# Attention scores from three fp32r products instead of one fp32 product, with the parts made on GpSimd and another order on VectorE

### Which function is being tuned?

```python
q = split_heads(h @ Wq.T + bq)          # 8 heads of 32 features
k = split_heads(h @ Wk.T + bk)
v = split_heads(h @ Wv.T + bv)
scores = jnp.einsum('bhqd,bhkd->bhqk', q, k) / np.sqrt(32)
scores = jnp.where(adj == 0, -jnp.inf, scores)
attn = jax.nn.softmax(scores, axis=-1)
out = jnp.einsum('bhqk,bhkd->bhqd', attn, v)
x = layernorm(h + out @ Wo.T + bo)      # heads joined again
```

### What does the change do?

q and k are still copied out of PSUM with their bias (ScalarE and VectorE), now into one buffer each instead of two. GpSimd makes a high fp32r part and a low remainder of each, and the scores are three products of those parts, accumulated in PSUM, with the four heads inside each product. GpSimd's output remainder moves ahead of its normalization. On ScalarE the exponentials of head 4 move ahead of the high part of the output. On VectorE the even copies, the copy of k, the maxima, the output's division and the remainder of the next x change places.

```diff
+                def split(g, n, whole, parts):
+                    pool.wait_ge(S["k_ready" if n else "q_ready"], g.count(1, 1))
+                    wait(pool, S["scores_ps"], g.count(2))
+                    part(pool)
+                    nc.gpsimd.tensor_scalar(parts[HIGH][:].rearrange("p t n -> p (t n)"),
+                                            whole[:].rearrange("p t n -> p (t n)"), 1.0, 1.0, ALU.mult, ALU.mult
+                                            ).then_inc(S["qk_parts"], 1)
+                    pool.wait_ge(S["qk_parts"], g.count(4, 2 * n + 1))
+                    part(pool)
+                    nc.gpsimd.tensor_tensor(parts[LOW][:].rearrange("p t n -> p (t n)"),
+                                            whole[:].rearrange("p t n -> p (t n)"),
+                                            parts[HIGH][:].bitcast(F32).rearrange("p t n -> p (t n)"),
+                                            ALU.subtract).then_inc(S["qk_parts"], 1)
...
                     if g.has(-2):
                         self.pool_rstd(pool, g + -2)
+                    if g.has(1):
+                        split(g + 1, 0, q_sb, q_parts)
+                        split(g + 1, 1, k_sb, k_parts)
+                    if g.has(-1) and not g.is_number(B):
+                        o_low(g + -1)
                     if g.has(-2) and not g.is_number(B + 1):
                         self.pool_normalize(pool, g + -2)
-                    if g.has(-1) and not g.is_number(B):
-                        o_low(g + -1)
...
                     if ot == 0:
-                        pe.wait_ge(S["q_ready"], g.count(1, 1))
-                        pe.wait_ge(S["k_ready"], g.count(1, 1))
+                        pe.wait_ge(S["qk_parts"], g.count(4, 4))
...
-                        for a in range(HG):
-                            last = nc.tensor.matmul(ps[:, BANK_S + a, qt * N:(qt + 1) * N],
-                                                    q_sb[head, g.par, ot, qt * P:(qt + 1) * P],
-                                                    k_sb[head, g.par, ot, :], start=True, stop=True)
+                        for i, (b, c) in enumerate(((HIGH, HIGH), (HIGH, LOW), (LOW, HIGH))):
+                            for a in range(HG):
+                                last = nc.tensor.matmul(ps[:, BANK_S + a, qt * N:(qt + 1) * N],
+                                                        q_parts[b][head, ot, qt * P:(qt + 1) * P],
+                                                        k_parts[c][head, ot, :], start=(i == 0), stop=(i == 2))
...
 # ScalarE, step
                         exps(g, 3)
+                        exps(g, 4)
                     if before:
                         o_high(g + -1)
                     if now:
-                        exps(g, 4)
                         pt_odd(g, 3)
...
 # VectorE: order of one step before and after (conditions left out)
-  masked_max 2, 3; y_sum(g-2); pt_even 0; stats(g-2); normalize_o(g-1); masked_max 4; pt_even 2;
-  masked_max 5, 6, 7; k_copy(g+1); pt_even 4; xt_low(g+2); masked_max(g+1) 0; pt_even 6; recip_sums; masked_max(g+1) 1
+  y_sum(g-2); masked_max 2; pt_even 0; masked_max 3; stats(g-2); masked_max 4; pt_even 2; normalize_o(g-1);
+  k_copy(g+1); masked_max 5, 6; pt_even 4; masked_max 7; masked_max(g+1) 0; pt_even 6; xt_low(g+2); masked_max(g+1) 1; recip_sums
```

More of the change, by code:

```diff
@@ L137, in graph_layers_kernel @@
         mj_low = sb("mj_low", [P, 2, DT, N], F32R)
-        q_sb = sb("q_sb", [P, 2, DT, N])
-        k_sb = sb("k_sb", [P, 2, DT, N])
+        q_sb = sb("q_sb", [P, DT, N])
+        k_sb = sb("k_sb", [P, DT, N])
+        q_parts = [sb(f"q_{p}", [P, DT, N], F32R) for p in "hl"]
+        k_parts = [sb(f"k_{p}", [P, DT, N], F32R) for p in "hl"]
         v_sb = sb("v_sb", [P, 2, NT, D])
@@ L630, in __init__ @@
                 super().__init__(L, ["q_ps", "k_ps", "v_ps", "q_ready", "k_ready", "v_ready",
+                                     "qk_parts",
                                      "scores_ps", "max_ready", "exp_ready",
@@ L735, in scores @@
                     if ot == 0:
-                        pe.wait_ge(S["q_ready"], g.count(1, 1))
-                        pe.wait_ge(S["k_ready"], g.count(1, 1))
+                        pe.wait_ge(S["qk_parts"], g.count(4, 4))
                     wait(pe, S["max_ready"], g.count(H, ot * HG))
                     for qt in range(NT):
-                        for a in range(HG):
-                            head = slice(a * DH, (a + 1) * DH)
-                            last = nc.tensor.matmul(ps[:, BANK_S + a, qt * N:(qt + 1) * N],
-                                                    q_sb[head, g.par, ot, qt * P:(qt + 1) * P],
-                                                    k_sb[head, g.par, ot, :], start=True, stop=True)
+                        for i, (b, c) in enumerate(((HIGH, HIGH), (HIGH, LOW), (LOW, HIGH))):
+                            for a in range(HG):
+                                head = slice(a * DH, (a + 1) * DH)
+                                last = nc.tensor.matmul(ps[:, BANK_S + a, qt * N:(qt + 1) * N],
+                                                        q_parts[b][head, ot, qt * P:(qt + 1) * P],
+                                                        k_parts[c][head, ot, :], start=(i == 0), stop=(i == 2))
                     last.then_inc(S["scores_ps"], 1)
@@ L875, in q_copy @@
                     act.wait_ge(S["q_ps"], g.count(1, 1))
-                    wait(act, S["scores_ps"], g.count(2, -2))
+                    wait(act, S["qk_parts"], g.count(4, -2))
                     for ot in range(DT):
-                        last = nc.scalar.activation(q_sb[:, g.par, ot, :], ps[:, BANK_X, ot * N:(ot + 1) * N],
+                        last = nc.scalar.activation(q_sb[:, ot, :], ps[:, BANK_X, ot * N:(ot + 1) * N],
                                                     ACT.Identity, bias=bias_q[self.L][:, ot:ot + 1])
@@ L961, in k_copy @@
                     dve.wait_ge(S["k_ps"], g.count(1, 1))
-                    wait(dve, S["scores_ps"], g.count(2, -2))
+                    wait(dve, S["qk_parts"], g.count(4))
                     for ot in range(DT):
-                        last = nc.vector.tensor_scalar(k_sb[:, g.par, ot, :], ps[:, BANK_PROJ, ot * N:(ot + 1) * N],
+                        last = nc.vector.tensor_scalar(k_sb[:, ot, :], ps[:, BANK_PROJ, ot * N:(ot + 1) * N],
                                                        bias_k[self.L][:, ot:ot + 1], None, ALU.add)
@@ L1030, in step @@
                         masked_max(g, 1)
-                    if now:
-                        masked_max(g, 2)
-                        masked_max(g, 3)
                     if g.has(-2):
@@ L1036, in step @@
                     if now:
+                        masked_max(g, 2)
                         pt_even(g, 0)
+                        masked_max(g, 3)
                     if g.has(-2):
@@ L1041, in step @@
                         last_normalize(g + -2)
+                    if now:
+                        masked_max(g, 4)
+                        pt_even(g, 2)
                     if before:
@@ L1045, in step @@
                         last_o_low(g + -1)
[L1046 to L1051, removed]
                     if after:
@@ L1054, in step @@
                     if now:
+                        masked_max(g, 5)
+                        masked_max(g, 6)
                         pt_even(g, 4)
-                    if g.has(2):
-                        self.dve_xt_low(dve, g + 2)
+                        masked_max(g, 7)
                     if after and not g.is_number(-1):
@@ L1061, in step @@
                         pt_even(g, 6)
-                        recip_sums(g)
+                    if g.has(2):
+                        self.dve_xt_low(dve, g + 2)
                     if after and not g.is_number(-1):
                         masked_max(g + 1, 1)
+                    if now:
+                        recip_sums(g)
                 return step
```

### What does the profiler show before the change?

One profiled execution on the slowest core, in us unless ns is written; L12 is line 12 of the kernel. 1 busy time (PEld: TensorE's weight loads), 2 busy tenths in 40 slices (PEclk: granted clock), 3 DMA queues, 4 the chain that ended last, 5 costly groups with the idle time before them and its releaser, 6 DMA issues.

```text
span 1336.8 us, 39989 instructions
## 1 busy us (share of the span) xinstructions
PE 1299.2 (97%) x11984; PEld 1098.1 (82%) x11984; DVE 1041.3 (78%) x3847; ACT 1053.0 (79%) x3187; POOL 580.3 (43%) x906
## 2 busy tenths in 40 slices
PE   7999999999999999999899999899999999999996
PEld 6888878888888888888689888788888888888885
DVE  5788867787878787777789998587877778777875
ACT  3444458888888888888767877688888888888885
POOL 3455523454445444544423333244445444544443
PEclk9999999999999999999999999999999999999999
DMA  4233310100010101010022222101010101010000
GB/s 147 98 116 115 102 72 25 41 36 37 31 39 31 39 31 39 31 39 25 34 96 108 97 109 88 49 26 41 33 39 31 39 31 38 33 39 31 32 25 33
DMA packets 50745, 71.84 MB, mean 54 GB/s; under 512 B 6000, under 2 KB 26096, under 8 KB 50672
## 3 DMA queue, kind: packets, MB, share of 16 engines
q1 hardware_dynamic: 50672, 70.93, 14.9%
HBM read 12.20 MB, written 8.39 MB: 15 GB/s over the span
## 4 chain that ended last, share of the span: by engine, by line
PE 84%; DVE 7%; issue 4%; ACT 2%; DMA 1%; DVEq 1%; POOL 1%; SPq 0%; POOLq 0%; ACTq 0%
PE ps L243 38%; PE ps L762 19%; PE ps L742 10%; PE ps L779 9%; PE ps L411 3%; PE ps L798 2%; PE ps L1145 2%; DVE stats L442 1%; DVE probs L1227 1%; DVE probs_t L1284 1%; ACT probs L897 1%; DVE probs_t L1238 1%; DMA x_res<-in_L_gnn_Wo 0%; DVE mean_var L450 0%; DMA x_in<-x_res 0%
## 5 line engine op out<-in xcount | busy, mean ns | idle before, releaser
L897 ACT ACTIVATE probs<-probs,neg_max 128x256 f32<-128x256 f32 x1024 | 509.5, 502 | 32.4 <-DVE neg_max L977 32.2
L977 DVE CUSTOM_DVE_ANT_0 probs<-ps,mask 128x256 f32<-128x256 f32 x1024 | 367.9, 416 | 8.8 <-PE ps L742 8.4
L762 PE MATMUL ps<-ident,probs 128*128 128x128 f32 x2048 | 321.7, 280 | 10.3 <-ACT probs L897 6.0
L762 PEld LDWEIGHTS ps<-ident,probs 128*128 128x128 f32 x2048 | 224.6, 140 | 107.6 <-issue 61.2
L672 POOL TENSOR_SCALAR recip_rep<-recip,defined 128x256 f32<-128x256 f32 x128 | 59.5, 475 | 371.0 <-DVE recip L992 371.0
L907 ACT ACTIVATE probs_t<-ps 128x512 f32<-128x512 f32 x256 | 153.0, 598 | 78.8 <-PE ps L762 78.8
L897 ACT ACTIVATION_READ_ACCUMULATOR probs<-probs,neg_max 128x1 f32 x1024 | 197.4, 193 | 0.0
L987 DVE COPY probs_t<-ps 128x512 f32<-128x512 f32 x256 | 175.6, 686 | 8.3 <-PE ps L762 6.2
L424 DVE TENSOR_TENSOR xt_l<-ps,xt_h 128x512 fp32r<-128x512 f32 x96 | 66.1, 689 | 134.9 <-ACT xt_h L419 134.9
L457 POOL TENSOR_SCALAR var_eps<-mean_var 128x2 f32<-128x2 f32 x128 | 24.5, 191 | 309.1 <-DVE mean_var L450 309.1
L469 POOL TENSOR_SCALAR y_out<-y_sb,mean_var,rstd 128x256 f32<-128x256 f32 x124 | 150.8, 1221 | 16.2 <-POOL rstd L461 16.2
(11 more groups left out here) (185 smaller groups left out, 3418.3 us busy)
## 6 DMA issues: line engine op xcount, KB each, us to landing
x_res<-y_out SPq DMA_DIRECT2D x96, 256.0 KB, 2.3
x_in<-x_res SPq DMA_DIRECT2D x96, 256.0 KB, 2.3
x_in<-in_x SPq DMA_DIRECT2D x32, 256.0 KB, 2.7
out_y<-y_out SPq DMA_DIRECT2D x32, 256.0 KB, 2.1
x_res<-in_L_gnn_W SPq DMA_DIRECT2D x3, 256.0 KB, 4.9
x_res<-in_L_gnn_Wq SPq DMA_DIRECT2D x2, 256.0 KB, 4.9
x_res<-in_L_gnn_Wk SPq DMA_DIRECT2D x2, 256.0 KB, 5.2
x_res<-in_L_gnn_Wv SPq DMA_DIRECT2D x2, 256.0 KB, 5.4
```

The costliest lines, as they stand in the source:

```text
L762: last = nc.tensor.transpose(ps[:, bank, kt * N + qt * P:kt * N + (qt + 1) * P], probs[:, h, qt, kt * P:(kt + 1) * P], ident[:])
L897: last = nc.scalar.activation(probs[:, h, qt, :], probs[:, h, qt, :], ACT.Exp, bias=neg_max[:, g.par, j:j + 1], scale=-1.0, accum_out=sums ...
L977: last = nc.vector.tensor_tensor_reduce(probs[:, h, qt, :], ps[:, BANK_S + h % HG, qt * N:(qt + 1) * N], mask[:, qt, :], -SCALE, HIGHEST, ...
```

### How long did it take before?

| what | value |
|---|---|
| median of 3 runs | 1339.58 us (1339.39 to 1341.69) |
| profiled execution, its own time | 1339.07 us |
| its span | 1336.8 us |
| busy PE / DVE / ACT / POOL | 1299.2 / 1041.3 / 1053.0 / 580.3 us |
| share of the chain that ended last: PE | 84% |
| score matmuls, PE busy | 146.7 us, 2048 records |
| granted TensorE clock, mean | 0.997 |

### What was expected?

The prediction took TensorE, busy for all of 200 us of attention, as the bound. Shorter score groups save 0.4 us per graph, 26 us over 64 graphs; 3 us given back leaves 23, so 1317 us, range 1285 to 1352.

### Faster or slower?

The kernel now needs 0.73% less time.

The changed kernel takes 1329.99 us (median of 4 runs, 1329.33 to 1332.55) against 1340.0 us for the kernel before in the same comparison: a ratio of 0.9927, with an interval of 0.991 to 0.9944. That is 10 us less; the prediction had 23 less. The sign was right; the gain was less than half of the forecast.

The account below looks back on a forecast made before the run.

Parts of the forecast that it names:

- The score products: Attention scores on TensorE: 24 fp32r matmuls in about 0.87 us per group against 1.08, 26 us less in all.
- the 0.15 us that the prediction put behind them: End of each score group on TensorE: a drain of some 0.15 us after six rounds of about 0.72.
- The give-back: Later maxima of head 5 and remainder of x ahead of q's projection: 0.05 us per graph, 3 us back.
- The path through GpSimd: From k's end through its copy and a split of about 2.5 us to the scores: fits, under 1 us over.
- What the order is worth: New engine orders in attention: k's copy comes earlier; little change expected where transposes already wait on copies.
- a path through GpSimd that comes 0.5 us late: Rival: k's copy, split and output remainder late in each of 64 graphs, no matmul gain, 1370 us; chance of slower 0.29.
- twice the smaller one: GpSimd's two scalings of 512 columns: about 0.95 us each, at twice the 475 ns.

### Why the size of the gain was wrong

**The score products: nearly right.** The prediction took 0.87 us for a group of 24 fp32r matmuls in place of 1.08 us for eight fp32 ones. It measured 0.91: six rounds of four heads with their starts 0.116 us apart, then 0.33 us to the next weight load. 128 groups at 0.163 us less are 20.9 us, where 26 were put down. The rounds were sized right; the 0.15 us that the prediction put behind them, which it took from no measurement, were 0.21. So four heads do run side by side in fp32r, and a weight load and a matmul every 0.03 us is kept up. The Trainium skill's "TensorEngine Tiling (Array Packing)", section "Tiling Modes", says that different tiles can load weights and multiply in parallel. This trace agrees: four weight loads stand within 0.19 us, and the next four start 0.116 us after them.

**The give-back: the term that failed.** The prediction said that the low remainder of x now follows a copy of VectorE's right ahead of the projection of q, and took 0.05 us per graph, 3 us in all, for that and for the later maxima of head 5. It saw the place, but gave it a price that was worked out from no row. It measured 0.16 us in each step of TensorE that doesn't end with the jump back of the engines' loop (the loop holds two steps, and 20 of the 64 steps end with the jump). The reason, and the main cause of the shortfall: the new order on VectorE makes the projection of q wait. Behind the score group of the next graph, VectorE takes the maxima of head 0 (0.70 us to the next start), copies head 6's transposed probabilities (copy 6, 0.60) and then makes the remainder of x (0.68), and q starts 0.11 us behind its end, as in all 38 steps without the jump. From the end of the scores that was 2.40 us in one step (405.33 to 407.73), where TensorE had the same work between them done in 2.25 us before (289.17 to 291.42). Three runs bear it out. With the remainder cut to 32 of 512 columns, which takes 0.18 us instead of 0.68, this wait vanished and the kernel took 1322.0 us, 8.0 less than the change. With the changed orders alone, on fp32 scores, the kernel took 1352.5 us, 12.4 more than before, the same stretch was 0.17 us longer, and q again started 0.11 us behind the remainder. With the remainder put back ahead of the maxima it took 1342.0 us, since the maxima and copy 6 then came later and the transposes waited instead: with the new order ScalarE makes the high part of x 0.23 us later against the scores (it ends 0.99 us after they begin, 0.76 before), and the scores are 0.16 us shorter.

**The sum.** 20.9 us less from the scores; 0.16 us in 44 steps is 7.0 back; in the 20 steps with the jump the stretch from the output projection to q grew by 0.11 us, 2.2 back. That leaves 11.7 less, and 10.0 was measured. Of the rest, the last two steps of the first attention layer show 1.15 us more (26.21 us before, 27.36 after); why was not tried. The steps with the jump lose for another reason than the remainder: this stretch is 2.12 us there with the remainder long, cut short, or in the old orders. In all of these q starts 0.46 to 0.53 us behind the start of the loop's branch instruction, against 0.46 to 0.49 in the kernel before. But the last transposes start 0.05 us later behind the output projection (1.49 us against 1.44), 0.12 us behind copy 6, and the branch 0.04 us later behind them (0.14 against 0.10). This goes with the products, since the orders of before don't remove it; why the two starts are later is not shown.

**The path through GpSimd: right.** It was predicted to fit with under 1 us over. In one step of the change the low part of k ended at 418.16 us and the scores started at 419.10, 0.94 us to spare:

```profile
416.06 0.62 POOL L685 TENSOR_SCALAR k_h<-k_sb 128x512 fp32r<-128x512 f32 x1 [0.30 <-DVE k_sb L985]
416.87 1.29 POOL L690 TENSOR_TENSOR k_l<-k_sb,k_h 128x512 fp32r<-128x512 f32 x1 [0.18 <-POOL k_h L685]
```

```profile
419.10 0.19 PEld L763 LDWEIGHTS ps<-k_h,q_h 32*128 32x128 f32 x4 [0.17 <-issue]
```

From the start of the scaling to the end of the low part it is 2.10 us, where the prediction had about 2.5; the scaling of 512 columns took 0.62 us and not 0.95.

**What the order is worth: larger than the prediction had it, both ways.** The prediction counted on the earlier copy of k, and expected the order to change little where transposes wait for copies. In the steps without the jump that was so: from the output projection to the last transposes it is 1.42 us, and was 1.43. But with the products alone, and the orders of before on VectorE and ScalarE, the kernel took 1370.5 us: the copy of k stands behind the maxima of heads 5 to 7, GpSimd waits 2.61 us for it, and the scores start 0.67 us late in each step. So products alone lose 30.4 us and the order alone loses 12.4, and together they gain 10. The new order is what makes the products pay, and it is also what takes a good part of the gain away. An order with only the copy of k moved was not run. The prediction had named 1370 us for a path through GpSimd that comes 0.5 us late, with no gain in the matmuls; that the products alone came to 1370.5 is chance, since the wait was longer and the matmuls did gain.

**Reading the profile.** TensorE is shown as busy for 199.94 of 200 us in the change and 200 of 200 before, so the busy share hides these waits: in the step shown, the last transposes are counted as running until 407.84 us, and the first matmul of q starts at 407.76. In that step no idle time is given for the weight loads ahead of q at 407.73 at all; in one with the jump the idle 0.18 us ahead of q is put down to "issue". The cause showed only when the end of VectorE's instruction was laid beside the start of TensorE's.

### What carries over to other kernels?

When TensorE's work between two points gets shorter or an instruction moves, count the chain of every other engine between the same two points: here 2.4 us of VectorE against 2.25 of TensorE, and the longer chain decides. A reordering that a new path needs has a price of its own, which a run of the order alone and a run of the arithmetic alone separate at once. TensorE was shown at 100% here and still waited: compare the start times of the same instructions from step to step.

### What did the runs show of the hardware that was not expected?

- GpSimd's scaling of 128x512 by constants took 0.62 to 0.63 us, while one of 128x256 with a column of scalars took 0.475: twice the smaller one was too much by half.
- A step that ends with the loop's jump back is longer on TensorE: from the output projection to q by 0.14 us in the kernel before (1.86 against 2.00) and by 0.27 us with the products and a short remainder (1.85 against 2.12). From the start of the branch instruction to q it is 0.46 to 0.49 us in the first and 0.46 to 0.51 in the second; most of the difference lies in when the branch starts, and its reason is open.
